# A fused decoder layer: the rounding of the context keys moved behind head 0's exponent bias on VectorE

## The edit

The wait for the keys and the two casts move from ahead of query_rest(0) to behind exp_bias(0), still ahead of query_rest(2). Nothing else changes, on VectorE or elsewhere.

```
--- before.py
+++ after.py
@@ -1024,10 +1024,6 @@
             dve.tensor_copy(xt1[:, :], ps_t[0][:, 0:P]).then_inc(xt_cp, 1)
 
 
-            dve.wait_ge(keys_got, 32)
-            for rows, tiles in ((P, slice(0, FT)), (KL, slice(FT, KT))):
-                dve.tensor_copy(keys_hi[0:rows, tiles, :], keys_raw[0:rows, tiles, :]).then_inc(keyshi_done, 1)
-
             def query_rest(part):
                 src, hi, lo = qf_part(part)
                 dve.wait_ge(qfhi_done, part + 1)
@@ -1099,6 +1095,10 @@
             for c in FIRST_ORDER[:CH - 2]:
                 maximum(0, c)
             exp_bias(0)
+
+            dve.wait_ge(keys_got, 32)
+            for rows, tiles in ((P, slice(0, FT)), (KL, slice(FT, KT))):
+                dve.tensor_copy(keys_hi[0:rows, tiles, :], keys_raw[0:rows, tiles, :]).then_inc(keyshi_done, 1)
             query_rest(2)
 
             dve.wait_ge(qc_mm, 2)
```

## The computation

```
x = x + self_attention(layernorm(x))            # 16 heads, d_k 64; weights only on the diagonal
x = x + cross_attention(layernorm(x), ctx)      # 16 heads over 1601 context keys of width 128:
    # q = query @ Wq + bq ; k = key @ Wk + bk ; v = value @ Wv + bv
    # attn = softmax(q k^T / 8) ; out = attn v ; out @ Wo + bo + residual ; layernorm
x = x + ffn(layernorm(x))                       # silu(x wg) * (x wu), then wd; integer weights / 127
```

## Baseline

| what | value |
| --- | --- |
| median of 3 runs | 167.07 us (167.06 to 167.19) |
| span of the profiled execution, slowest core (first to last instruction) | 165.7 us |
| spans of the 8 cores | 162.2 to 165.7 us |
| TensorE busy | 152.2 us, 92% |
| VectorE busy | 111.2 us, 67% |
| ScalarE busy | 96.5 us, 58% |
| GpSimd busy | 28.2 us, 17% |
| chain that ended last, by engine | PE 80%, DVE 6%, DMA 4%, issue 4%, ACT 2% |

### Profiler output for the unedited kernel

How to read it: one execution, slowest core, us unless ns; L and a number is a source line. 1 busy time by engine, 2 the same in 40 slices (tenths; PEclk the granted TensorE clock), 3 DMA queues, 4 the chain that set the end, 5 groups by cost and what they waited for, 6 DMA issues and landing times.

```text
span 165.7 us, 3648 instructions; the slowest of 8 cores (162.2 to 165.7 us)
## 1 busy us (share of the span) xinstructions
PE 152.2 (92%) x1059; PEld 133.9 (81%) x1059; DVE 111.2 (67%) x284; ACT 96.5 (58%) x272; POOL 28.2 (17%) x39
## 2 busy tenths in 40 slices
PE   3559999998698899999999999999999999999874
PEld 3359777767597687999999999999999999999443
DVE  0345863343987886888977977977977877845532
ACT  0534875323618678677677668668659659664001
POOL 2241678002998200000000000000000000000110
PEclk9965996559999999999999999999999999999999
DMA  4889988100000000000000000000000000000000
GB/s 76 235 285 298 276 213 241 51 0 0 4 0 0 0 0 4 2 0 6 0 0 0 6 0 0 4 0 2 4 0 2 0 4 0 0 4 0 2 0 16
DMA packets 6848, 7.18 MB, mean 43 GB/s; under 512 B 749, under 2 KB 5934, under 8 KB 6830
## 3 DMA queue, kind: packets, MB, share of 16 engines
q1 hardware_dynamic: 6830, 6.96, 15.1%
HBM read 6.89 MB, written 0.07 MB: 42 GB/s over the span
## 4 chain that ended last, share of the span: by engine, by line
PE 80%; DVE 6%; DMA 4%; issue 4%; ACT 2%; POOL 1%; SPq 1%; DVEq 0%; ACTq 0%; POOLq 0%
PE ps_zy L590 19%; PE ps_t L580 14%; PE ps_s L567 7%; PE ps_s L571 7%; PE ps_s L568 7%; DMA w_pq<-in_pq 4%; PE ps_s L590 3%; PE ps_t L413 2%; PE ps_t L478 2%; PE ps_zy L616 2%; PE ps_t L468 2%; PE ps_zy L448 1%; PE ps_s L506 1%; PE ps_s L448 1%; ACT probs L831 1%
## 5 line engine op out<-in xcount | busy, mean ns | idle before, releaser
L842 ACT ACTIVATE pt_hi<-ps_t 128x512 fp32r<-128x512 f32 x64 | 33.1, 517 | 26.3 <-PE ps_t L580 25.3
L1050 DVE TENSOR_REDUCE mx<-ps_s 128x1 f32<-128x288 f32 (+1 forms) x64 | 35.4, 571 | 14.4 <-PE ps_s L571 14.3
L1078 DVE TENSOR_TENSOR pt_lo<-ps_t,pt_hi 128x512 fp32r<-128x512 f32 x64 | 36.3, 583 | 3.7 <-ACT pt_hi L842 3.5
L831 ACT ACTIVATE probs<-ps_s,ebias 128x512 f32<-128x512 f32 (+1 forms) x64 | 37.7, 593 | 0.7 <-DVE ebias L1069 0.6
L580 PE MATMUL ps_t<-ident,probs 128*128 128x128 f32 (+1 forms) x208 | 33.4, 273 | 0.4 <-ACT probs L831 0.4
L580 PEld LDWEIGHTS ps_t<-ident,probs 128*128 128x128 f32 (+1 forms) x208 | 24.8, 140 | 3.7 <-issue 1.1
L567 PE MATMUL ps_s<-ctx_hi,qf_hi 128*128 128x288 f32 (+1 forms) x64 | 25.9, 404 | 0.9 <-ACT probs L831 0.9
L590 PE MATMUL ps_zy<-pt_hi,keys_hi 128*128 128x256 f32 (+1 forms) x91 | 26.3, 289 | 0.0
L590 PE MATMUL ps_zy<-pt_lo,keys_hi 128*128 128x256 f32 (+1 forms) x91 | 26.0, 286 | 0.0
L590 PE MATMUL ps_zy<-pt_hi,keys_lo 128*128 128x256 f32 (+1 forms) x91 | 25.4, 280 | 0.0
L571 PE MATMUL ps_s<-ctx_hi,qf_lo 128*128 128x288 f32 (+1 forms) x64 | 22.2, 347 | 1.5 <-DVE qf_lo L1035 1.5
(11 more groups left out here) (192 smaller groups left out, 243.0 us busy)
## 6 DMA issues: line engine op xcount, KB each, us to landing
ctx_raw<-in_ctx_t SPq DMA_DIRECT2D x1, 800.5 KB, 9.4
keys_raw<-in_ctx_k SPq DMA_DIRECT2D x1, 768.0 KB
w_pk<-in_pk SPq DMA_DIRECT2D x1, 512.0 KB, 5.8
w_pq<-in_pq SPq DMA_DIRECT2D x1, 512.0 KB, 7.2
w_pv<-in_pv SPq DMA_DIRECT2D x1, 512.0 KB, 9.0
w_wo<-in_wo SPq DMA_DIRECT2D x1, 512.0 KB, 10.9
w_wv<-in_wv_t SPq DMA_DIRECT2D x1, 512.0 KB, 11.3
w_po<-in_po SPq DMA_DIRECT2D x1, 512.0 KB, 11.1
```

The lines of the kernel that those rows point to most:

```text
L831: act.activation(probs[:, u % 2, CUTS[c]:CUTS[c + 1]], ps_s[:, c, 0:w], ACT.Exp, bias=ebias[:, u:u + 1], scale=TEMP, accum_out=sums[:, u, ...
L842: act.activation(hi, src, ACT.Copy).then_inc(pthi_done, 1)
L1050: return dve.tensor_reduce(mx[:, u, c:c + 1], ps_s[:, c, 0:chunk_width(c)], AX.X, ALU.max)
L1078: dve.tensor_tensor(lo, src, hi.bitcast(F32), ALU.subtract).then_inc(ptlo_done, 1)
```

## A guess before measuring

The prediction took the bound to be a chain in which TensorE waits for the first low part, behind VectorE's casts of the keys. Its sum was 167.07 - 1.5 - 0.5 + 0.2 = 165.3 us, range 164.5 to 166.6 us.

## Measured

The kernel now needs 1.0% less time.

The changed kernel takes 165.51 us (median of 4 runs, 164.63 to 165.65) against 167.06 us before (4 runs, 167.00 to 167.19): a ratio of 0.9898 with a 95% interval from 0.9867 to 0.9929, so 1.2 to 2.2 us faster. The profiled execution has a span of 163.1 us, on core 6.

The account below looks back on a forecast made before the run.

Parts of the forecast that it names:

- The wait of TensorE: Before L571 in head 0: without the casts ahead, the low part starts near 42.95 us, giving back 1.51 us.
- The step that failed: Before L571: VectorE's order made TensorE's 1.51 us wait, the rounded keys being used only some 20 us later.
- this term: Head 0's bias: nb, no longer behind keys_lo, takes about 0.2 us; 1.0 us less, ScalarE taking back about 0.5.
- The price: Casts ahead of the third low part, with keys_lo and weight scaling later, perhaps under head 1's bias: 0.2 us lost.
- The three terms: Whole kernel: 1.5 us from TensorE's wait, 0.5 us from nb, 0.2 us lost to later holds.
- The rival: keys_lo starts between the casts, the small one stands 3.4 us, head 1's bias slips 1.4 us: 168.4 us; slower 0.07.

## Review

### Why the prediction was right on the time, and where its reading was wrong

**The main cause.** The gain comes from VectorE no longer standing behind GpSimd. In the kernel before, the two casts of the context keys (SBUF to SBUF) ran beside GpSimd's operations for bv_wo (two inputs from SBUF each) and took 3.23 us (2.03 and 1.28) instead of 1.08, and nb, the first of the two one-element operations that make head 0's exponent bias, ran beside GpSimd's subtraction for keys_lo and took 1.18 us instead of 0.22. With the casts left in their old place and only GpSimd made to wait (bv_wo for the casts, keys_lo for the bias), the stretch from the copy of the transposed input to the end, which is the same work on every core, was 121.7 us, as with the change, against 124.2 us before. The Trainium skill ("SBUF — State Buffer", section on SBUF's two separate sides) says that VectorE and GpSimd share a port pair as an exclusive lock, held for a whole instruction against VectorE operations in a two-port mode, or with two SBUF inputs if the GpSimd operation reads SBUF. The trace agrees for nb, which ended with GpSimd's subtraction (50.03 and 50.01 us), and for the casts: the first, started 1.2 us before GpSimd's multiplication ended, ran on for 0.8 us behind it, and the second ended 0.1 us behind GpSimd's first addition (44.97 and 44.88 us).

**The wait of TensorE.** The prediction said that taking the casts out of the way lets the first low part start near 42.95 us and gives back the 1.51 us that TensorE waited before its first matmul with that part (L571). The low part started at 42.94 us and the wait was gone. The size was a little small: counted from the copy, L571 moved from 3.86 to 2.17 us, 1.7 us, because the idle time in the row counts only from the end of L568, while without the wait L571 began 0.13 us after L568, inside its 0.29 us. The maxima and nb came 1.76 us earlier.

**The step that failed.** The prediction said that VectorE's order made this wait. It did not, by itself: with that order kept and GpSimd quiet, the casts took 1.08 us, ended at 42.66 us, and VectorE then waited 0.25 us for ScalarE's high part. The order only placed the casts beside GpSimd's operations for bv_wo. The prediction had noticed that the first cast ended 0.8 us behind GpSimd, and took from it that the casts need about 1 us unhindered (1.09 us measured); but it used this for nb and for the price at the new place, and not for the 3.23 us that made TensorE wait.

**nb.** The prediction said that without the hold nb would be 1.0 us shorter, of which about 0.5 us would reach the end, because ScalarE's rounding of the next queries would then come ahead of the first exponential. nb lost 0.96 us. With keys_lo alone held back until after the bias, the stretch fell by 0.7 us, so this term was too small, and ScalarE's rounding took only about 0.25 us of it: in the trace after, the bias was there at 47.47 us and the first exponential, behind that rounding, started at 47.81 us, 0.34 us later, while with the bias later than the rounding it started 0.10 us behind it. One more subtraction of GpSimd (128x1024) placed across nb in the changed kernel held it again, to 0.87 us, and cost 0.4 us.

**The price.** The prediction gave 0.2 us for the casts at their new place and for later holds. Nothing was paid: from head 0's last turned tile to the end both kernels take 108.0 us.

**The sum and the median.** The three terms gave a gain of 1.8 us and 165.3 us; they measured 1.76 + 0.7 - 0 = 2.5 us on every core, yet the median fell by 1.55 us only, to 165.51 us. So the closeness of the forecast is in part luck, two deviations that cancel. About a microsecond of the local gain is missing from the timed median. In five of nine timed executions of the changed kernel (the one at 165.50 us among them) the slowest core had a span of 164.0 to 164.5 us with a mean granted clock of 0.958, while in all traces of it, 32 cores, no span was over 163.4 us. A clock that falls to its lower level once more, near 55 us, cost 1.4 us on three cores in two neighbouring kernels. Added to the copies at 41.0 to 41.7 us of the late cores and the 121.7 us behind them it would give spans of 164.1 to 164.8 us. But no trace of the changed kernel has it, and the one traced core with a mean clock of 0.958 had its lowered clock ahead of the copy and a span of 161.4 us; so that this is what the median contains is likely and not shown.

**The rival.** The prediction's way to slower (168.4 us; 167.07 + 1.4 is 168.5) was that keys_lo starts between the two casts and holds the small second one for 3.4 us. It didn't come: the casts ran back to back, 1.09 us together, and ended at 48.51 us; keys_lo started at 48.52.

### What to carry to other kernels

Before moving an operation of VectorE because it is in the way, compare its duration with that of the same work at another time, and look at what GpSimd runs beside it: an SBUF-only operation that is long there and ends with an operation of GpSimd has probably been held, and shifting GpSimd's work in an experiment shows it. Here GpSimd's work had slack, and moving it cured the wait as well as reordering VectorE did. Short operations on the critical chain suffer the most in proportion: 0.22 us became 1.18 us for nb and 1.28 us for the small cast. Where cores reach a common point at different times, measure from that point to the end; a gain of 0.7 us was plain there and invisible in the medians.

### What the runs showed of the hardware that was not expected

- Casting the keys, 128x1536 and 65x128 elements, took 1.08 to 1.09 us when no operation of GpSimd with two inputs ran beside it and 3.23 us when they did: 0.95 and 0.22 us against 2.03 and 1.28 us. The second, small cast thus took six times its time.
- The hold goes both ways. GpSimd's first addition for bv_wo (128x512) started in both kernels 1.6 us after the copy; with the casts beside it, it took 1.79 us, and without them 1.28 us. First before, then after:

```profile
43.09 1.79 POOL L345 TENSOR_TENSOR bv_wo<-bv_wo 128x512 f32<-128x512 f32 x1
42.97 1.28 POOL L345 TENSOR_TENSOR bv_wo<-bv_wo 128x512 f32<-128x512 f32 x1
```

- A maximum of VectorE, whose input is in PSUM, was not held: in the trace after, the one over 128x512 elements took 0.69 us at 50.91 us, in the middle of GpSimd's subtraction for keys_lo, and 0.69 us at 57.52 us, with GpSimd idle.
- GpSimd's one-input scaling of weights didn't hold VectorE in this way. In the trace after, nb of head 1 has two inputs from SBUF and ran while gate_w was under way, and took 0.32 us, ending 0.7 us before gate_w did:

```profile
52.90 1.18 POOL L362 TENSOR_SCALAR gate_w<-gate_int 128x384 f32<-128x384 int32 x1 [0.22 <-POOL keys_lo L354]
...
53.09 0.32 DVE L1063 SCALAR_TENSOR_TENSOR nb<-mx,t_bk 128x1 f32<-128x1 f32 x1
```

  By the rule in the Trainium skill ("SBUF — State Buffer", section on SBUF's two separate sides) it would have stood until 54.08 us; the measurement decides here, for this pair of instructions. In the kernel whose GpSimd work was shifted, nb of head 1 took 0.22 us, at 53.03 us, inside gate_w (52.22 to 53.40 us).
- The granted clock can fall from 2.4 to 1.2 GHz (1.00 to 0.50 in the rows of the windows) when TensorE has been busy 2.49 of the 3.00 us before, on some cores of an execution and not on others that run the same instructions with the same busy time. It came at 54.8 to 55.8 us on three traced cores, lasted 3.4 us and cost about 1.4 us. The cause is not shown.
